# The first two blocks of a language-model tower in another order on four engines, with the expert weights loaded in eight pieces

### What does this kernel compute?

```python
h = where(text, tok_emb[ids], codebook[ids - 8000] @ proj_w.T)      # D = 512
n = layernorm(h)
gate_x, gate_a = sigmoid(n @ W_in.T)                                # 2 x 512
a = exp(-8 * gate_a * softplus(a_param))
h = h + scan(a, sqrt(1 - a * a) * gate_x * n)                       # along each sequence
n = layernorm(h)
w = top2(softmax(n @ G))                                            # 8 experts of 64
act = silu(n @ gate_w.T) * (n @ up_w.T)
h = h + (act * w) @ down_w + ((n @ lora_A.T) * w) @ lora_B
```

### What does the change do?

The lists of calls of blocks 0 and 1 are put in another order on TensorE, ScalarE, VectorE and GpSimd. On TensorE the gates of block 0 are placed between the turnings of both blocks, `turn_back(0, t)` comes before `gate(1, 3)` instead of after it, and warming transposes stand at three places of the start. On ScalarE the square roots of block 0 are taken in two pairs with other work between them. The expert weights come in eight pieces, not seven, staged in other buffers, and TensorE waits for each piece where it first uses it. The 21 routing steps of block 0 run together on VectorE, with `turn_logits(0)` ahead of the first expert product. At the start the index steps and a memset change places, and in block 3 two second norms stand earlier and their standard deviations are worked out in halves.

```diff
...
 PIECE = 1024
-NP = FW // PIECE
+
+FFN_AT = (0, 1024, 2048, 3072, 4096, 5120, 5632, 6656, FW)
+NP = len(FFN_AT) - 1
 OUT_OF_RANGE = 1 << 20
...
+        def win_piece(n):
+            return slice(n * PIECE, (n + 1) * PIECE)
+
         def piece(n):
-            return slice(n * PIECE, (n + 1) * PIECE)
+            return slice(FFN_AT[n], FFN_AT[n + 1])
         win_stage = [decay[:, 0:2, :], decay[:, 2:4, :], x_full[:, 0:2, :], x_full[:, 2:4, :]]
-        ffn_stage = [hidden[:, 2 * TT:2 * TT + 2, :], hidden[:, 2 * TT + 2:3 * TT, :],
-                     x_full[:, 0:2, :], prod[:, 0:2, :], hidden[:, 2 * TT:2 * TT + 2, :],
-                     prod[:, 0:2, :], prod[:, 0:2, :]]
+        ffn_stage = win_stage[2:] + [hidden[:, 2 * TT:2 * TT + 2, :],
+                                     hidden[:, 2 * TT + 2:3 * TT, :]] + [prod[:, 0:2, :], prod[:, 2:3, :]] * 2
         ffn_stage = [s.rearrange("p c t -> p (c t)") for s in ffn_stage]
...
                 sp.dma_start(win_stage[n].rearrange("p c t -> p (c t)"),
-                             w_in[:, piece(n)]).then_inc(win_in[n], 16)
+                             w_in[:, win_piece(n)]).then_inc(win_in[n], 16)
             for n in range(NP):
-                if n == 0:
-                    sp.wait_ge(latents_in, ROWS_IN)
+                if n < 2:
+                    sp.wait_ge(win_lo_ready, 2 * n + 6)
                 if n == 2:
-                    sp.wait_ge(win_lo_ready, 6)
-                if n == 3:
+                    sp.wait_ge(text_in, ROWS_IN)
+                if n == 4:
                     sp.wait_ge(select_ready, 1)
-                if n == 4:
-                    sp.wait_ge(ffn_lo_ready, 1)
-                if n == 5:
-                    sp.wait_ge(ffn_lo_ready, 4)
-                if n == 6:
-                    sp.wait_ge(ffn_lo_ready, 6)
+                if n > 5:
+                    sp.wait_ge(ffn_lo_ready, n - 1)
                 sp.dma_start(ffn_stage[n], w_ffn[:, piece(n)]).then_inc(ffn_in[n], 16)
...
                 def gate_part(c):
+                    if b == 0:
+                        pe.wait_ge(ffn_lo_ready, c + 1)
                     expert(b, c, 0, gates_of[c])
...
                 else:
-                    if b == 0:
-                        turn_logits(b)
                     up_part(0)
...
             def down(b):
+                if b == 0:
+                    pe.wait_ge(ffn_lo_ready, NP)
                 if b < NB - 2:
...
             pe.wait_ge(ident_in, 16)
+            keep_warm(14)
             turn_latents_0(0)
             pe.wait_ge(proj_hi_ready, 1)
             pe.wait_ge(small_lo_ready, 1)
             project(0, 0)
+            keep_warm(12)
             turn_latents_0(1)
-            project(0, 2)
             turn_1(0, 0)
             turn_1(0, 1)
-            keep_warm(8)
+            project(0, 2)
+            keep_warm(4)
             pe.wait_ge(x1_lo_ready, 2)
-            for m in range(KC):
+            for m in range(3):
                 gate_weights(m)
                 gate_group(0, m, halves(0), True)
             turn_1(0, 2)
             turn_1(0, 3)
+            gate_weights(3)
+            gate_group(0, 3, halves(0), True)
             pe.wait_ge(x1_lo_ready, 4)
             gate_group(0, 0, halves(1))
+            pe.wait_ge(x1_full, 2)
+            turn_latents(1)
             gate_group(0, 1, halves(1))
             pe.wait_ge(x1_full, TT)
-            turn_latents(1)
+            project(1, 0)
             gate_group(0, 2, halves(1))
             gate_group(0, 3, halves(1))
-            project(1, 0)
+            project(1, 2)
             gate_weights(4)
             gate(0, 4)
-            project(1, 2)
             gate_weights(5)
             gate(0, 5)
+            gate_weights(6)
+            gate(0, 6)
             turn_1(1, 0)
             turn_1(1, 1)
-            gate_weights(6)
-            gate(0, 6)
+            gate_weights(7)
+            gate(0, 7)
             turn_1(1, 2)
             turn_1(1, 3)
-            gate_weights(7)
-            gate(0, 7)
             gate(1, 0)
             gate(1, 1)
             gate(1, 2)
-            gate(1, 3)
             for t in range(TT):
                 turn_back(0, t)
+            gate(1, 3)
+            pe.wait_ge(mixed, 2)
+            turn_latents(2)
             gate(1, 4)
             gate(1, 5)
-            pe.wait_ge(mixed, TT)
-            turn_latents(2)
-            gate(1, 6)
             turn_2(0, 0)
             pe.wait_ge(latent_T_ready, 4)
             turn_2(0, 1)
+            gate(1, 6)
+            turn_2(0, 2)
+            turn_2(0, 3)
+            pe.wait_ge(mixed, TT)
             project(2, 0)
             gate(1, 7)
-            turn_2(0, 2)
-            turn_2(0, 3)
-            project(2, 2)
-            pe.wait_ge(ffn_lo_ready, NP)
             pe.wait_ge(small_lo_ready, 2)
             pe.wait_ge(select_ready, 1)
             router_logits(0)
+            project(2, 2)
+            turn_logits(0)
             experts(0)
...
-            def roots(b):
-                for c in range(KC):
+            def roots(b, channels=range(KC)):
+                for c in channels:
                     act.wait_ge(clamped, KC * b + c + 1)
...
             def copy_logits(b):
+                if b == 0:
+
+                    act.wait_ge(ffn_lo_ready, NP)
                 act.wait_ge(logits_done, b + 1)
...
                 if b == 0:
-                    copy_logits(b)
+                    exp_logits(b)
                 if b < NB - 1:
                     decays(b + 1, KC - 1)
                 silu(b, 0)
-                if b == 0:
-                    exp_logits(b)
                 if not early:
...
             high_1(0, 1)
+            high_win(4)
+            high_win(5)
...
             act.activation(ap_sb[:, 12:13], ap_sb[:, 0:1], ACT.Tanh)
-            high_win(4)
-            high_win(5)
+            high_1(0, 2)
+            high_1(0, 3)
             high_win(6)
             high_win(7)
-            high_1(0, 2)
-            high_1(0, 3)
             full_1(0, 2)
             full_1(0, 3)
             act.wait_ge(soft_dve, 13)
             act.wait_ge(win_lo_ready, 4)
             gate_tanh(0, 0)
+            copy_latents(1)
             high_ffn(0)
             gate_tanh(0, 1)
-            copy_latents(1)
             decays(0, 0)
             gate_tanh(0, 2)
+            high_ffn(1)
             gate_tanh(0, 3)
-            high_ffn(1)
             decays(0, 1)
+            gate_tanh(0, 4)
+            roots(0, (0, 1))
             high_ffn(2)
-            gate_tanh(0, 4)
             gate_tanh(0, 5)
-            decays(0, 2)
             high_1(1, 0)
             high_1(1, 1)
-            high_ffn(3)
             gate_tanh(0, 6)
+            decays(0, 2)
             high_1(1, 2)
             high_1(1, 3)
-            high_ffn(4)
             gate_tanh(0, 7)
             decays(0, 3)
-            roots(0)
-
-            act.wait_ge(ffn_lo_ready, 3)
+            roots(0, (2, 3))
+            high_ffn(3)
+
+            act.wait_ge(ffn_lo_ready, 2)
             for j in range(TT):
                 full_1(1, j)
             gate_tanh(1, 0)
+            high_ffn(4)
             gate_tanh(1, 1)
             high_ffn(5)
             gate_tanh(1, 2)
             gate_tanh(1, 3)
+            copy_latents(2)
             decays(1, 0)
             gate_tanh(1, 4)
             gate_tanh(1, 5)
-            copy_latents(2)
-            high_ffn(6)
-            decays(1, 1)
-            gate_tanh(1, 6)
             high_2(0, 0)
             high_2(0, 1)
-            gate_tanh(1, 7)
+            high_ffn(6)
+            high_ffn(7)
+            gate_tanh(1, 6)
             high_2(0, 2)
             high_2(0, 3)
+            decays(1, 1)
+            gate_tanh(1, 7)
+            copy_logits(0)
             decays(1, 2)
...
             dve.wait_ge(ids_in, 16)
-            dve.tensor_scalar(idx_tmp[:, 0, :], ids_sb[:, :], 0.0, float(OUT_OF_RANGE),
-                              ALU.is_lt, ALU.mult).then_inc(idx_step, 1)
             dve.tensor_scalar(idx_tmp[:, 1, :], ids_sb[:, :], float(VOCAB), float(OUT_OF_RANGE),
                               ALU.is_lt, ALU.mult).then_inc(idx_step, 1)
             dve.tensor_scalar(image_idx[:, :], ids_sb[:, :], float(VOCAB), None, ALU.subtract)\
                 .then_inc(idx_step, 1)
-            dve.wait_ge(idx_step, 3)
+            dve.tensor_scalar(idx_tmp[:, 0, :], ids_sb[:, :], 0.0, float(OUT_OF_RANGE),
+                              ALU.is_lt, ALU.mult).then_inc(idx_step, 1)
+            dve.wait_ge(idx_step, 2)
             dve.tensor_tensor(image_idx[:, :], image_idx[:, :], idx_tmp[:, 1, :], ALU.max)\
                 .then_inc(idx_step, 1)
+            dve.wait_ge(idx_step, 3)
             dve.tensor_tensor(text_idx[:, :], ids_sb[:, :], idx_tmp[:, 0, :], ALU.max)\
...
             low_win(1)
-            low_win(2)
-            low_win(3)
             embed(0, 0)
```

(91 more changed lines are left out.)

### What did one profiled run look like?

The page is one execution under the profiler, slowest core; times in us unless marked ns, Lnnn a source line. Parts: engine busy times, 40 slices in busy tenths (PEclk is TensorE's granted clock), DMA queues, the critical chain, the costliest instruction groups (busy, mean ns, idle before and its releaser), DMA issues.

```text
span 325.3 us, 3954 instructions
## 1 busy us (share of the span) xinstructions
PE 297.7 (92%) x1472; PEld 246.4 (76%) x1472; DVE 219.1 (67%) x447; ACT 135.3 (42%) x217; POOL 61.2 (19%) x68
## 2 busy tenths in 40 slices
PE   0388979989898999999999999999999998999996
PEld 0177958868586688888888888888888886888874
DVE  6766588696986986755599956733669876356431
ACT  5146775947536332235466322235493302122200
POOL 7758045772010000074020000010000000000000
PEclk9999998999999999999999999999999999999999
DMA  5438300240000001102000001100000001000011
GB/s 182 141 96 297 99 1 8 71 138 10 0 0 1 2 0 64 66 21 62 2 1 0 3 0 64 66 0 0 0 2 0 0 3 64 32 34 0 0 61 68
DMA packets 6594, 13.52 MB, mean 42 GB/s; under 512 B 1738, under 2 KB 2073, under 8 KB 6576
## 3 DMA queue, kind: packets, MB, share of 16 engines
q1 hardware_dynamic: 4352, 10.05, 9.0%
q0 software_dynamic: 1792, 2.91, 3.1%
q10 hardware_dynamic: 432, 0.33, 0.3%
HBM read 10.90 MB, written 4.19 MB: 46 GB/s over the span
## 4 chain that ended last, share of the span: by engine, by line
PE 76%; DVE 12%; ACT 4%; issue 3%; DMA 2%; POOL 1%; POOLq 0%; DVEq 0%; ACTq 0%
PE ring L263 16%; PE ring L265 16%; PE ring L264 16%; PE rows L263 6%; PE rows L265 5%; PE rows L264 5%; PE turn L298 3%; PE turn L378 2%; DVE chan L992 2%; DVE x_lo L943 2%; DMA latents<-codebook,image_idx 1%; PE ring L370 1%; DVE hidden L911 1%; DVE chan L987 1%; PE ring L327 1%
## 5 line engine op out<-in xcount | busy, mean ns | idle before, releaser
L263 PE MATMUL ring<-x_hi,ffn_hi 128*128 128x512 f32 x144 | 57.0, 396 | 0.5 <-DVE prod L1082 0.2
L265 PE MATMUL ring<-x_hi,ffn_lo 128*128 128x512 f32 x144 | 56.3, 391 | 0.0
L264 PE MATMUL ring<-x_lo,ffn_hi 128*128 128x512 f32 x144 | 56.1, 390 | 0.0
L263 PE MATMUL ring<-xg_hi,win_hi 128*128 128x512 f32 (+1 forms) x108 | 40.7, 376 | 0.0
L1412 POOL TENSOR_SCALAR rstd<-moments 128x4 f32<-128x4 f32 (+1 forms) x9 | 3.4, 376 | 192.9 <-DVE moments L920 192.7
L264 PE MATMUL ring<-xg_lo,win_hi 128*128 128x512 f32 (+1 forms) x108 | 39.6, 367 | 0.0
L265 PE MATMUL ring<-xg_hi,win_lo 128*128 128x512 f32 (+1 forms) x108 | 39.6, 366 | 0.0
L712 ACT ACTIVATE xg_hi<-prod 128x512 fp32r<-128x512 f32 x20 | 12.6, 630 | 48.2 <-DVE prod L1082 48.2
L263 PEld LDWEIGHTS ring<-x_hi,ffn_hi 128*128 128x128 f32 x144 | 27.1, 188 | 6.7 <-DVE prod L1082 0.7
L263 PE MATMUL rows<-ffn_hi,xg_hi 128*128 128x512 f32 x80 | 31.9, 399 | 0.1
L265 PEld LDWEIGHTS ring<-x_hi,ffn_lo 128*128 128x128 f32 x144 | 27.0, 188 | 5.8
(11 more groups left out here) (160 smaller groups left out, 565.8 us busy)
## 6 DMA issues: line engine op xcount, KB each, us to landing
out<-hidden SPq DMA_DIRECT2D x16, 256.0 KB, 2.0
hidden<-w_ffn SPq DMA_DIRECT2D x3, 512.0 KB, 3.9
prod<-w_ffn SPq DMA_DIRECT2D x3, 512.0 KB, 4.1
decay<-w_in SPq DMA_DIRECT2D x2, 512.0 KB, 5.1
x_full<-w_in SPq DMA_DIRECT2D x2, 512.0 KB, 4.0
x_full<-w_ffn SPq DMA_DIRECT2D x1, 512.0 KB, 4.2
chan<-proj ACTq DMA_DIRECT2D x1, 256.0 KB, 4.9
latents<-codebook,image_idx POOLq DMA_INDIRECT x16, 2.7
```

What stands on the lines that cost most here:

```text
L263: pe.matmul(acc, w_hi, x_hi, start=first, stop=False)
L264: pe.matmul(acc, w_hi, x_lo, start=False, stop=False)
L265: return pe.matmul(acc, w_lo, x_hi, start=False, stop=last)
```

### How long did it take before?

| | before |
|---|---|
| time, median of 3 runs (lowest to highest) | 326.44 us (326.23 to 326.52) |
| the profiled execution: its time / its span | 327.14 us / 325.3 us |
| TensorE matmul busy | 297.7 us (92%) |
| VectorE busy | 219.1 us (67%) |
| ScalarE busy | 135.3 us (42%) |
| GpSimd busy | 61.2 us (19%) |
| TensorE's part of the chain of waits | 76% |
| VectorE's part of the chain of waits | 12% |

### What was predicted before the run?

It took TensorE, full from about 125 us, as the bound, so earlier gains count whole: 2.2 + 1.0 + 0.8 = 4.0 us, from 326.4 to 322.4 us, range 318.8 to 325.8.

### Faster or slower?

Faster: a run takes 3.0% less time than it did.

The changed kernel takes 317.32 us (median of 4 runs, 316.63 to 317.75) against 326.48 us before; the ratio is 0.9699, with a 95% interval of 0.9676 to 0.9722. The profiled execution took 317.46 us, its span is 315.7 us.

What follows compares the result with a forecast made beforehand.

Steps and rivals of the forecast that it cites:

- What TensorE gains before 125 us reaches the end whole: Whole kernel: TensorE is full from about 125 us, so any time it gains earlier shortens the kernel by as much.
- The wait of 2.2 us for the norm and 1.7 us of lower clock behind it go: 3.9 us: At turn_1 of block 1: earlier projections and gates 4 to 6 give TensorE work through the wait; 3.9 us gone.
- The scan ends 5 us earlier, less the 2.8 us of gate(1, 3) that now stands behind turn_back: 2.2 us: At turn_back(0), which started at 68.4 us: scan 5.0 us earlier, minus gate(1, 3)'s 2.8 us, nets 2.2 us.
- its reasons for an earlier scan: Block 0's scan: two weight splits leave VectorE's list, two square roots go early, norms come sooner; estimated 5 us together.
- most of the first gain would be lost in waiting for the scan: Between turn_1 of block 1 and turn_back(0): of 3.9 us gained first, most goes into waiting; net there 2.2 us.
- Second norm and router 1.0 us, routing 0.8 us, and no more until the first expert is weighed: From 80 us: about 1.0 of 1.4 us idle and 0.8 of the 1.1 us routing wait go; VectorE's work limits more.
- The start and block 3 are worth little: Kernel's start and block 3: the edits there were given no figure in the sum.
- The strongest way to the other side is the two added table loads of 1.28 us, with a scan that ends no earlier: ScalarE, block 0: added loads keep the scan's end at 68.4 us, giving 329.2 us; chance of slower overall 0.11.

### Why was the prediction wrong?

The direction was right and the size was not: 4.0 us were forecast (322.4 us), 9.16 us were measured (326.48 to 317.32 us, ratio 0.9699). The main cause of the gain, 4.3 of the 9.7 us by which TensorE is ahead at its end in the two traces, is a pair: TensorE's gates of block 0 were placed so that they fill the wait for block 1's norm, and the scan on VectorE was divided so that it ends when those gates end. On the kernel before, against about 326.4 us, the woven gates alone gain nothing (327.47 us), the divided scan alone gains 1.0 us (325.35 us), and both together gain 3.2 us (323.14 us). In the changed kernel the scan put back in one piece costs 3.8 us (321.16 us); the four turnings of block 1 put back in their old places cost 0.9 us (318.23 us), which is not clear of the noise, while block 1's projections stay early there. The move of turn_back ahead of gate(1, 3) was not tried apart. The rest of the 9.2 us lies in smaller pieces: about 2.0 us at the start, about 2.0 us between the second norm and the routing weights, and 1.8 us in block 3 (these by the traces, block 3 by a run).

- "What TensorE gains before 125 us reaches the end whole." Held. It was 8.3 us ahead at the first down products and 9.7 us at the last, the difference being a gain of its own in block 3.
- "The wait of 2.2 us for the norm and 1.7 us of lower clock behind it go: 3.9 us." Held: from the end of gate 5 to the start of block 1's gates TensorE took 11.1 us before (44.86 to 55.97) and 6.9 us after (42.9 to 49.82): 4.2 us.
- "The scan ends 5 us earlier, less the 2.8 us of gate(1, 3) that now stands behind turn_back: 2.2 us." This is the step that failed, and the mis-sized term is the end of the scan: 9.1 us earlier (68.40 to 59.29 us), not 5. The arithmetic around it held: 9.1 - 2.8 = 6.3 us is what TensorE had gained at that place, 2.0 us of it from the start. The 9.1 us have two parts. The last tanh of block 0 ends 5.5 us earlier (56.77 to 51.24 us), because the gates do: the last of them ends 6.9 us earlier (56.14 to 49.19 us), and its tanh loses 1.4 us of that behind two copies on ScalarE that wait for the turnings. The prediction had worked out most of what the gates gain, but does not name it among its reasons for an earlier scan. And the way from that tanh to the end of the scan shrank from 11.6 to 8.05 us, since two of four channels, 1.9 us each, no longer stand on it; this was one of its reasons, without a figure of its own. Another, the two weight splits that leave VectorE's list, does not explain it: in the trace of before VectorE stands idle for 2.3 us ahead of the scan until the square roots come. With the scan put back in one piece the changed kernel's scan ended at 63.05 us, and the kernel took 321.16 us, 3.8 us more. The forecast that most of the first gain would be lost in waiting for the scan is what happens with the gates woven alone, where TensorE waited 3.6 us for it; in the changed kernel it waits 0.6 us.
- "Second norm and router 1.0 us, routing 0.8 us, and no more until the first expert is weighed." The sum held, partly by luck: 2.0 us by the two traces (29.42 us before, 27.45 us after, from the end of gate(1, 3) to the end of turn_weights), and nothing more from there to the down products. The wait for the routing went whole (1.1 us), but TensorE's idle time around turn_2 and the router only shrank from 1.4 to 1.1 us; the other 0.6 us is less busy time in the same work. What holds turn_2 in the changed kernel is GpSimd: the statistics are done at 65.8 us, but four gathers for block 2 stand ahead of the standard deviation in its list until 69.1 us, and VectorE waits 3.0 us for it. Which of the edits there gave the 2.0 us was not tried apart.
- "The start and block 3 are worth little." Wrong by 3.8 us together. At the start 0.9 us come from an earlier first gate (22.67 to 21.73 us) and about 1.1 from a gate half that fills the wait of 1.57 us behind turn_1(0, 3). In block 3 TensorE waited 1.24 us for the norm; with only those edits undone the changed kernel took 319.10 us, 1.8 us more. Both waits stood in the trace of before.
- "The strongest way to the other side is the two added table loads of 1.28 us, with a scan that ends no earlier." The loads were there, at 40.79 and 44.39 us, and ScalarE was busy for 4.96 of the 5 us from 42 to 47 us. But TensorE had gates to do until 45.6 us, and by 49.66 us ScalarE had caught up and waited 0.5 us for TensorE. The kernel without them was the slower one.

On that last point the Trainium skill, "ScalarE: Activation LUTs", section "Table sets: the hidden batching unit", has the rule to do all exps together and then all sqrts. Here the run that follows it took 321.16 us and the one that breaks it 317.32 us; the two added loads took 2.56 us of ScalarE's time, and for them two channels of the scan left the way behind the last tanh. The same page, section "What ACT_TABLE_LOAD costs", puts a change of set at about 2.66 us with a drain; in this trace the tanh ends at 40.77, the load runs from 40.79 to 42.07 and the square root starts at 42.08 us, so the whole change took 1.31 us, and it is this measured figure that counts here.

### What carries over to other kernels?

Where two engines take turns in holding up a third, price the moves as a pair: take from the trace when each of the two would be done with both moves made, since each move alone hands most of the wait to the other engine. When a chain is to end earlier, follow it back to its last input and add what that input gains to what leaves the chain behind it, rather than guess one figure for its end. And go through every wait of the limiting engine that the diff touches, at the far end of the kernel too, before calling a part small.

### What did the runs show of the hardware?

A lower granted clock followed a wait of TensorE in four of these runs and not in a fifth. After waits of 2.0 us (divided scan alone), 2.2 us (before), 3.6 us (woven gates alone) and 3.8 us (undivided scan) a stretch of 5 us behind was granted 0.66, 0.66, 0.66 and 0.50 of full speed, so part or all of it ran at 1.2 GHz in place of 2.4. After the wait of 1.76 us, with the turnings in their old places, the same stretches show 1.00. Why these differ was not tried.

At the start the granted clock tells less. In the changed kernel the projections at 19 to 21 us start 0.43 us apart with 26 keep-warm transposes (products with the identity that only keep TensorE busy) ahead of them, just as they do in the kernel before with none there; later on they start 0.23 us apart. Yet 18 to 20 and 20 to 22 us were granted 0.79 and 0.50 in the changed kernel and 1.00 and 1.00 in the kernel before. With the scan undivided, whose start is the same as the changed kernel's, the two stretches were granted 1.00 as well, so what the added transposes are worth stays open.
